# Attention loop and last norm chains reordered in a two-layer spectral kernel on eight cores

## What was changed

In the attention loop `copy_flat` of the next step stands directly behind the filter and ahead of the products; the piecewise sums stand between two head copies, and the last pieces are cut differently (16 to 33 in one for the cross sum, 16 to 28 into a buffer of its own for the energy sum). In the last step `by_mode` makes the turned operand first and the other one in a bank of its own later. One of two clock-keeping matmuls behind the loop goes. In the next stage ScalarE copies a part's forward spectrum ahead of the squares of images, and the two forward transforms of a part are signalled apart. In the last stage the first group's norm chain (table load and root on ScalarE, small operations on VectorE) moves ahead of filters, squares and the copy of quad 6, which passes from ScalarE to VectorE; the first two `add_skip` move behind the second group's chain, the scalings on ScalarE move behind its roots, and two clock-keeping matmuls ahead of the last stage go.

```diff
@@ -308,10 +308,17 @@
...
+    along(bank, pq)
+    return along_turned(turned, pq, rows, cols)
...
+def along(bank, pq):
...
     nc.tensor.matmul(bank[:, 0:at], K("f_re"), pq[0], start=True, stop=False)
-    nc.tensor.matmul(bank[:, 0:at], K("f_im"), pq[1], start=False, stop=True)
+    return nc.tensor.matmul(bank[:, 0:at], K("f_im"), pq[1], start=False, stop=True)
...
+def along_turned(turned, pq, rows, cols):
@@ -1179,6 +1186,7 @@
...
     e_rows, x_rows = keep("e_rows", T), keep("x_rows", T)
+    e_mid, pix_var, mean_sq = keep("e_mid", T), keep("pix_var", T), keep("mean_sq", T)
     e_part, x_part = keep("e_part", T), keep("x_part", T)
@@ -1212,7 +1220,7 @@
...
-        bank = ps[5] if m > 4 and m % 2 else ps[7]
+        bank = (ps[7], ps[5], ps[0])[k] if m == LAST else ps[5] if m > 4 and m % 2 else ps[7]
         return bank[:, k * GCOLS:k * GCOLS + size(m)]
@@ -1272,7 +1280,7 @@
...
-    BY_ACT = (0, 2, 4, 6, 7)
+    BY_ACT = (0, 2, 4, 7)
@@ -1397,19 +1405,24 @@
...
             if m >= 1:
-                pe.wait_ge(conv_ready, m if m < 5 else m - 1)
-                pe.wait_ge(o_sb, m if m < 5 else m - 1)
+                pe.wait_ge(conv_ready, m if m < 5 or m == LAST else m - 1)
+                pe.wait_ge(o_sb, m if m < 5 or m == LAST else m - 1)
             o_bank, y_bank = mode_bank(m, 0), mode_bank(m, 1)
...
                 parts.append((P, T, flat[m % 2][:, P:2 * P], K("same_img")[:, 0:T]))
-            for at, n, sums, unit in parts:
-                nc.tensor.matmul(o_bank[:, at:at + n], sums, unit, start=True, stop=True)
+            if m < LAST:
+                for at, n, sums, unit in parts:
+                    nc.tensor.matmul(o_bank[:, at:at + n], sums, unit, start=True, stop=True)
             for at, n, sums, unit in parts:
...
             last.then_inc(oy_ps, 1)
+            if m == LAST:
+                for at, n, sums, unit in parts:
+                    last = nc.tensor.matmul(o_bank[:, at:at + n], sums, unit, start=True, stop=True)
+                last.then_inc(oy_ps, 1)
@@ -1421,7 +1434,8 @@
...
                 pe.wait_ge(zero_done, 1)
-            pe.wait_ge(o_sb, m + 1)
+            if m < LAST:
+                pe.wait_ge(o_sb, m + 1)
             pe.wait_ge(y_sb, m + 1)
@@ -1464,8 +1478,9 @@
...
                     heads(pe, f)
-        pe.wait_ge(pix_rows_ready, 1)
-        nc.tensor.matmul(base_tot, K("ones"), base_rows[:, :], start=True, stop=True).then_inc(base_in, 1)
+            if m == 5:
+                pe.wait_ge(pix_rows_ready, 1)
+                nc.tensor.matmul(base_tot, K("ones"), base_rows[:, :], start=True, stop=True).then_inc(base_in, 1)
         attend(LAST)
@@ -1474,11 +1489,13 @@
...
         nc.tensor.matmul(conv_tot, K("twos"), e_rows[:, :], start=True, stop=False)
-        keep_clock(ps[6], CLOCK4)
+        pe.wait_ge(conv_done, 2)
+        nc.tensor.matmul(conv_tot, K("twos"), e_mid[:, :], start=False, stop=False)
+        keep_clock(ps[6], 1)
...
         nc.tensor.matmul(cross_tot, K("twos"), x_part[:, :], start=False, stop=True).then_inc(chain_in, 1)
-        pe.wait_ge(conv_done, 2)
+        pe.wait_ge(conv_done, 3)
         nc.tensor.matmul(conv_tot, K("twos"), e_part[:, :], start=False, stop=True).then_inc(chain_in, 1)
@@ -1526,16 +1543,19 @@
...
                 image_sums(0)
-            if s == QUADS + 1:
-                spectral_sums(0)
             if s in part_at:
                 c = part_at[s]
+                parts = [pq4[:, k, images_of(c), :] for k in range(SIDES)]
                 waves4_copied(pe, PARTS[c + 1] // NIM - 1)
...
                     pe.wait_ge(u4_sb, c)
+                along(ps[6], parts).then_inc(fwd4_ps, 1)
+                if s == QUADS:
+                    spectral_sums(0)
+                if c >= 1:
                     pe.wait_ge(v4_sb, c)
-                along_both(ps[6], ps[7][:, 0:columns_of(c)], [pq4[:, k, images_of(c), :] for k in range(SIDES)], P, MF).then_inc(fwd4_ps, 1)
+                along_turned(ps[7][:, 0:columns_of(c)], parts, P, MF).then_inc(fwd4_ps, 1)
@@ -1549,15 +1569,13 @@
...
             nc.tensor.matmul(last_bank[m % 4], K("inv_w"), half4[m % 2], start=True, stop=True).then_inc(out5_ps, 1)
-        pe.wait_ge(v_ready, QUADS - 1)
-        keep_clock(ps[2], CLOCK4)
-        image_sums(1)
         last_rows(0)
...
         last_columns(0)
+        image_sums(1)
         last_rows(2)
+        last_columns(1)
         spectral_sums(1)
-        last_columns(1)
         last_rows(3)
@@ -1583,6 +1601,8 @@
...
             nc.scalar.copy(ysp[:, group(m)], mode_bank(m, 1)).then_inc(y_sb, 1)
+            if m == LAST:
+                act.wait_ge(oy_ps, QUADS + 1)
             nc.scalar.copy(spec_o[:, group(m)], mode_bank(m, 0)).then_inc(o_sb, 1)
@@ -1626,6 +1646,7 @@
...
         def energies_of_last():
+            act.wait_ge(conv1_ready, NPARTS)
             for i in range(PARTS[NPARTS - 1], T):
@@ -1653,30 +1674,30 @@
...
                 nc.scalar.activation(quad(m_img, m), quad(m_img, m), ACT.Gelu).then_inc(m_ready, 1)
+            if s == QUADS:
+                nc.scalar.activation(tiny[:, :], stat[:, 0:1], ACT.Sqrt, scale=0.0)
+                root_of(0, 0)
             if 2 <= s < QUADS + 2:
...
                     copy_waves4(m, nc.scalar.copy).then_inc(rf4_act, 1)
-                if m < QUADS - 2:
-                    square_images(m, 0, NIM)
-            if s == QUADS + 1:
-                nc.scalar.activation(tiny[:, :], stat[:, 0:1], ACT.Sqrt, scale=0.0)
-                square_filtered(2)
-                root_of(0, 0)
             if s in part_at:
                 c = part_at[s]
-                act.wait_ge(fwd4_ps, c + 1)
+                act.wait_ge(fwd4_ps, 2 * c + 1)
                 nc.scalar.copy(VU3[:, :, images_of(c)], ps[6][:, 0:columns_of(c)].rearrange("p (t f) -> p f t", f=MF)).then_inc(u4_sb, 1)
+            if 2 <= s < QUADS:
+                square_images(s - 2, 0, NIM)
             if s in after_at:
...
                 square_images(QUADS - 2, 0, 2)
-        root_of(0, 1)
-        square_images(QUADS - 2, 2, NIM)
-        square_images(QUADS - 1, 0, NIM)
-        square_herm(1)
-        energies_of_last()
+            if s == QUADS + 1:
+                root_of(0, 1)
+                square_images(QUADS - 2, 2, NIM)
+                square_images(QUADS - 1, 0, 1)
+        square_images(QUADS - 1, 1, NIM)
+        square_filtered(2)
@@ -1689,28 +1710,27 @@
...
             nc.scalar.copy(half4[m % 2], ps[m % 2]).then_inc(half5_sb, 1)
-        act.wait_ge(scales, 2)
         last_half(0)
-        skip(0)
+        energies_of_last()
+        square_herm(1)
         last_half(1)
-        skip(1)
         last_half(2)
         root_of(1, 0)
+        act.wait_ge(scales, 2)
+        skip(0)
+        root_of(1, 1)
         last_half(3)
-        skip(2)
-        root_of(1, 1)
-        skip(3)
+        for m in range(1, 4):
+            skip(m)
         act.wait_ge(scales, 3)
         for m in range(4, QUADS):
+            last_half(m)
             skip(m)
-            last_half(m)
...
         link = linker(dve)
-        link(nc.vector.memset(e_rows[:, :], 0.0))
-        link(nc.vector.memset(x_rows[:, :], 0.0))
         link(nc.vector.memset(base_rows[:, :], 0.0))
@@ -1742,11 +1762,6 @@
...
-        def filtered(ms):
...
-            filter_only(ms)
-            cross_only(ms)
@@ -1770,42 +1785,37 @@
...
             link(nc.vector.tensor_copy(herm_sq[:, :], herm_bank[:, 0:T]))
+            link(nc.vector.tensor_copy(xg[0][:, :], herm_bank[:, T:2 * T]))
             link(stt(herm_sq[:, :], herm_sq[:, :], K("half_energy"), herm_sq[:, :], ALU.mult, ALU.mult))
-            link(tt(e_rows[:, :], e_rows[:, :], herm_sq[:, :], ALU.add))
...
-            link(nc.vector.tensor_copy(xg[0][:, :], herm_bank[:, T:2 * T]))
             link(stt(xg[0][:, :], xg[0][:, :], K("half_energy"), xg[0][:, :], ALU.mult, ALU.mult))
...
             link(stt(xg[1][:, :], dc_mix[:, :], K("not_dc"), spec_o[:, 0:T], ALU.mult, ALU.mult))
-            link(tt(x_rows[:, :], x_rows[:, :], xg[1][:, :], ALU.add))
+            tt(x_rows[:, :], x_rows[:, :], xg[1][:, :], ALU.add).then_inc(cross_done, 1)
...
+        def base_moments():
...
+            dve.wait_ge(base_in, 1)
+            link(nc.vector.tensor_copy(mean_sq[:, :], mix_mean))
+            link(tt(mean_sq[:, :], mean_sq[:, :], mean_sq[:, :], ALU.mult))
+            link(stt(pix_var[:, :], pix_tot, 1.0 / PIX, mean_sq[:, :], ALU.mult, ALU.subtract))
...
-        def add_rows(products, part, total, lo, hi, last_done):
...
-            ins = nc.vector.tensor_reduce(part[:, :], products[:, lo * T:hi * T].rearrange("p (f t) -> p t f", t=T), AX.X, ALU.add)
-            if hi == MF:
-                ins.then_inc(last_done, 1)
-                return
-            link(ins)
-            ins = tt(total[:, :], total[:, :], part[:, :], ALU.add)
-            if lo == 16:
-                ins.then_inc(last_done, 1)
-                dve.wait_ge(last_done, 1)
```

(115 more changed lines are left out.)

## The computation

```python
x = x + spectral_conv(group_norm(x), W)             # layer 0, 32 -> 32 channels
xa = group_norm(x)                                  # layer 1: 32 images of 128x128 per core
xn = inorm(xa)
k, q, v = fno(xn, Kcw, Ksw), fno(xn, Qcw, Qsw), fno(xn, Vcw, Vsw)   # 32 heads
av = softmax(q @ k.T / sqrt(64 * 64)) @ v           # attention between the 32 images
p = fno(av, Pcw, Psw)                               # heads mixed back to one channel
a = inorm(p + xa)
m = fno(inorm(a), m0cw, m0sw, inner_norm=True, act=gelu)
m = fno(m, m1cw, m1sw, inner_norm=True)
x = x + inorm(m) + a
```

## Where the time went without the edit

| | before |
|---|---|
| median of 3 runs (lowest to highest) | 425.76 us (425.56 to 428.07) |
| profiled execution: its time, its span on the slowest core | 425.63 us, 423.8 us |
| cores' spans | 420.4 to 423.8 us |
| busy PE / DVE / ACT / POOL | 324.8 / 321.6 / 159.2 / 59.8 us |
| chain that ended last: PE / DVE / issue / ACT | 48% / 30% / 13% / 6% |
| 330 to 345 us: PE / DVE / ACT busy, PEclk | 11.68 / 11.98 / 4.27 of 15 us, 1.00 |
| 345 to 360 us | 13.29 / 11.92 / 4.96 of 15 us, 0.89 |
| 360 to 375 us | 15.00 / 14.57 / 8.82 of 15 us, 1.00 |
| 375 to 390 us | 13.05 / 13.01 / 9.91 of 15 us, 1.00 |
| 390 to 405 us | 12.84 / 11.83 / 10.52 of 15 us, 0.89 |
| 405 to 424 us | 13.05 / 12.86 / 10.14 of 19 us, 0.91 |

### Profiler output for the unedited kernel

The page is one execution under the profiler, slowest core; times in us unless marked ns, Lnnn a source line. Parts: engine busy times, 40 slices in busy tenths (PEclk is TensorE's granted clock), DMA queues, the critical chain, the costliest instruction groups (busy, mean ns, idle before and its releaser), DMA issues.

```text
span 423.8 us, 11178 instructions; the slowest of 8 cores (420.4 to 423.8 us)
## 1 busy us (share of the span) xinstructions
PE 324.8 (77%) x4718; PEld 202.0 (48%) x4718; DVE 321.6 (76%) x679; ACT 159.2 (38%) x488; POOL 59.8 (14%) x53
## 2 busy tenths in 40 slices
PE   0589477545667776876766999899999888998776
PEld 0575233323333444543434577435656555776553
DVE  1769568744478987876779776997788778988885
ACT  2763112111131221222210743665564323576763
POOL 1000000000000000799503800000000000400005
PEclk9999887977788999999998999999999989999899
DMA  8999999999999999999995035400211141000014
GB/s 227 330 340 314 333 343 335 329 327 339 328 332 339 341 337 339 329 334 326 319 315 187 2 95 154 126 29 17 89 66 40 53 118 35 1 2 0 2 49 151
DMA packets 22466, 85.51 MB, mean 202 GB/s; under 512 B 1872, under 2 KB 10192, under 8 KB 14096
## 3 DMA queue, kind: packets, MB, share of 16 engines
q1 hardware_dynamic: 21904, 82.35, 59.0%
q10 hardware_dynamic: 512, 2.45, 1.8%
HBM read 78.50 MB, written 6.29 MB: 200 GB/s over the span
## 4 chain that ended last, share of the span: by engine, by line
PE 48%; DVE 30%; issue 13%; ACT 6%; DMA 2%; SPq 0%; DVEq 0%; ACTq 0%
PE banks L522 14%; PE banks L499 8%; DVE bulk L902 4%; DVE mixed L673 3%; PE banks L925 3%; PE banks L1294 2%; DVE twin L670 2%; DMA xs<-in_x 2%; PE banks L423 2%; ACT bulk L609 2%; PE banks L430 2%; PE banks L489 2%; DVE bulk L2015 2%; PE banks L321 2%; PE banks L963 1%
## 5 line engine op out<-in xcount | busy, mean ns | idle before, releaser
L522 PE MATMUL banks<-bulk 128*32 128x256 f32 x1040 | 78.4, 421 | 56.5 <-issue 31.1
L609 ACT COPY bulk<-banks 64x128 f32<-64x128 f32 x130 | 35.2, 271 | 143.4 <-PE banks L499 142.6
L670 DVE TENSOR_TENSOR twin<-banks,cst 128x512 f32<-128x512 f32 x64 | 44.1, 689 | 52.3 <-PE banks L522 52.0
L522 PEld LDWEIGHTS banks<-bulk 128*32 128x32 f32 x1040 | 33.2, 116 | 87.0 <-issue 41.8
L306 POOL TENSOR_TENSOR bulk<-coef,cst 128x1024 f32<-128x1024 f32 x24 | 47.0, 2001 | 193.0 <-DVE coef L797 170.6
L673 DVE TENSOR_REDUCE mixed<-twin 128x64 f32<-128x512 f32 x64 | 66.9, 1046 | 2.2
L499 PE MATMUL banks<-cst,bulk 128*64 128x128 f32 x520 | 47.4, 308 | 1.0 <-DVE bulk L359 1.0
L499 PEld LDWEIGHTS banks<-cst,bulk 128*64 128x64 f32 x520 | 30.3, 149 | 31.2 <-issue 27.1
L932 ACT COPY bulk<-banks 128x512 f32<-128x512 f32 x45 | 25.1, 591 | 25.1 <-PE banks L925 25.0
L925 PE MATMUL banks<-bulk 32*32 32x256 f32 x1056 | 29.1, 400 | 3.0 <-issue 1.3
L1294 PE MATMUL banks<-cst,bulk 128*64 128x128 f32 x256 | 21.9, 322 | 3.9 <-DVE bulk L2008 2.9
(11 more groups left out here) (351 smaller groups left out, 537.8 us busy)
## 6 DMA issues: line engine op xcount, KB each, us to landing
bulk<-in_w SPq DMA_DIRECT2D x64, 1024.0 KB, 14.9
xs<-in_x SPq DMA_DIRECT2D x4, 512.0 KB, 9.1
g_d<-mixed SPq DMA_DIRECT2D x16, 128.0 KB, 2.6
mixed<-g_d SPq DMA_DIRECT2D x4, 512.0 KB, 4.1
mix_d<-twin SPq DMA_DIRECT2D x8, 256.0 KB, 2.7
mixed<-mix_d SPq DMA_DIRECT2D x4, 512.0 KB, 4.6
out<-bulk SPq DMA_DIRECT2D x8, 256.0 KB, 2.2
bulk<-in_vp ACTq DMA_DIRECT2D x1, 1120.0 KB, 11.8
```

Of the source, the lines that this page charges most:

```text
L522: last = nc.tensor.matmul(bank[32 * q:32 * q + 32, b * KY * T:(b + 1) * KY * T], operands[:, at:at + 4 * KY], weights_of(j)[:, k * KY * T: ...
L609: last = nc.scalar.copy(x_tiles[rows, j % XTILES, :, f, :], spec_bank(j)[rows, 0:2 * PAIRS].rearrange("p (m a) -> p m a", a=2))
L670: tt(t.rearrange("p (s k o) -> p s k o", s=SETS, k=KY), ps[4 + j % 4].rearrange("p (s k o) -> p s k o", s=SETS, k=KY), K("own_ky").unsquee ...
```

## Forecast, written ahead of the run

No engine is full where the change acts; VectorE and TensorE wait for each other, so time saved on their alternating chain counts. 2.5 + 1.7 + 1.5 + 2.0 - 0.7 - 0.5 = 6.5 us: 425.8 becomes 419.3 us, range 416.0 to 423.0.

## On the chip

The edit saved 1.1% of the run time.

The kernel after takes 422.0 us (median of 7 runs, lowest 419.99), the kernel before 426.47 us (7 runs). The ratio of the two is 0.9892, with a 95% interval of 0.987 to 0.9913, which is 4.6 us less (3.7 to 5.5). One execution of the kernel after took 431.46 us, with two cores of one die longer than all others at a lower clock, and is left out of the ratio. The profiled execution took 419.99 us with spans of 415.5 to 418.2 us, against 425.63 us and 420.4 to 423.8 us before.

A forecast was written before the change was run, and what follows sets the result against it.

The forecast's parts named there:

- Faster by over 1%: Whole kernel: the outcome given a chance of 0.77, against 0.19 for within 1% and 0.04 for slower.
- Loop steps: Attention loop: TensorE's 1.21 us wait for the flat copy mostly goes in two last steps, about 0.4 us earlier: 2.5 us.
- Behind the loop: Behind the loop: VectorE's 1.86 us wait shrinks with one clock-keeping matmul less and the turned operand first: 1.7 us.
- Next stage: Next stage: VectorE's 1.12 us wait for a part's copy behind ScalarE's squares, counted for two parts: 1.5 us.
- Last stage: Last stage: earlier first norm chain; VectorE's waits of 0.68 and 1.35 us and two adds moved behind count: 2.0 us.
- Given back by the adds: Last stage: the adds moved behind delay the last spectra and give back about 0.7 us.
- The lower clock: Last stage: without the clock-keeping matmuls the inverse transforms may run at a lower granted clock, charged with 0.5 us.
- The strongest way to a slower kernel: Behind the loop and last stage: fewer fillers leave TensorE at the lower clock, ending at 428 us; slower had chance 0.04.

## Afterwards

### Why the prediction was right in direction and too large in the loop

The forecast was 419.3 us, 6.5 us less than the 425.8 us known then; the kernel took 422.0 us, 4.6 us less than the kernel before (3.7 to 5.5), in the range given. "Faster by over 1%" came by a narrow margin: 1.1% in the middle of an interval from 0.9 to 1.3%.

The main cause of the gain is the new order of the last stage. The first group's norm chain (table load, root, small operations) stands directly behind the last Gelu, the adds behind the second group's chain, and two clock-keeping matmuls are gone. From the last Gelu to the end the mean of the cores fell from 35.9 to 33.7 us: the last reciprocal came 2.9 us sooner behind the last Gelu (19.0 to 16.1 us), and the end gave back 0.8 us (16.8 to 17.6 us). This part alone took 0.9968 of the time of the kernel before (0.9939 to 0.9998), 1.4 us less. The gain is one at TensorE's lower clock: in the old order a stretch of it lengthens this stage on every core, in the new order on almost none. At full clock, by an estimate further down, the two orders take about the same.

The loop with the sums behind it gave 1.8 us by the traces, and alone 1.6 us (ratio 0.9962, 0.9937 to 0.9987). Of the 1.8 us, 0.8 us are the loop on cores at full clock (59.8 us before, 59.0 us after, from the probabilities to the reciprocal), 0.6 us the clock-keeping matmuls at the lower clock, and 0.4 us a stretch at the lower clock at the start of the loop, where three cores had it before and one after. The part copy ahead of the squares gave 1.0 us by the traces, on all cores alike.

- **Loop steps, said to be worth 2.5 us: mis-sized; this is the step that failed.** The prediction took TensorE's wait of 1.21 us for the flat copy out of two steps, and a little out of two earlier ones. The wait went from the first of the two and fell to 0.52 us in the second, but only part of it was time: VectorE's copy then waited 0.49 us for TensorE. And in the last step TensorE reached its last attend while the loads of mixed pixels held the DMA engines, and stood still in the midst of it for 0.3 to 1.1 us. The flat copies of the last two steps were 7.12 us behind those before them in the kernel before (medians of the cores), and 6.58 and 7.48 us in the kernel after. With the loads issued later, and nothing else changed, the last step took 6.33 us on the median core. So the first of these two steps gained 0.55 us, and the last, which would have gained 0.8 us, lost 0.36 us. Of the earlier steps one gained 1.1 us and the next lost 0.6 us. From the probabilities to the last flat copy the sum of the median steps fell from 52.65 to 51.97 us, 0.7 us and not 2.5.
- **Behind the loop, said to be worth 1.7 us: read from a core that was not typical.** The prediction took VectorE's wait of 1.86 us for two clock-keeping matmuls (3.56 us) as one of the kernel. It was one of three cores of eight, on which TensorE ran at the lower clock there (0.54 granted from 347 to 350 us on core 6). On core 0, at the full 2.4 GHz, the two took 1.96 us and the wait was 0.16 us. From the end of the last sum to the reciprocal the mean of the cores fell from 2.1 to 1.5 us. The turned operand first did save 0.63 us ahead of the last sum (4.84 to 4.21 us from the flat copy to it), and the longer sum (1.06 in place of 0.42 us) took exactly that back. With one clock-keeping matmul less alone, and no other change, the kernel took 0.9958 (0.9927 to 0.9988) of the time before, 1.8 us less. Its trace shows 0.5 us at this place, also on the cores that were at the lower clock there; why the time fell by more is open.
- **Next stage, said to be worth 1.5 us: right in kind, 1.0 us in size.** The wait of 1.12 us for ScalarE's part copy is gone. It was there for one part; that for the other was 0.51 us on the core read, and stood behind the last Gelu. The stretch to the last Gelu fell from 36.4 to 35.4 us. That no engine is full where the change acts, as the prediction put it, does not hold for this stage by the rows: TensorE was busy for 15.00 of 15 us from 360 to 375 us, though a busy TensorE may be waiting for data.
- **Last stage, said to be worth 2.0 us: 2.9 us in the mean, about 1.4 us at full clock.** The reciprocal came 2.2 us earlier up to the second group's first reciprocal and 0.7 us more between its two, from which one add of 0.69 us was taken. But the wait of 1.35 us for the second group's sums, which the prediction counted, was the lower clock's doing, as that behind the loop. On core 6 of the kernel before the inverse transforms ahead of these sums took 3.44 us. The kernel with one clock-keeping matmul less behind the loop has the same last stage; on its core 0, at full clock, they took 2.26 us and VectorE did not wait:

```profile
392.54 2.26 PE L1294 MATMUL banks<-cst,bulk 128*64 128x128 f32 x32 [0.71 <-DVE bulk L2008]
...
397.64 0.18 DVE L1961 TENSOR_SCALAR bulk<-banks 128x16 f32<-128x16 f32 x1
```

  On the three cores of that kernel with no lower clock between the last Gelu and the last reciprocal, this stretch took 17.55 us; on all other cores with the old last stage 18.6 to 20.0 us. In the kernel after it took 16.1 us on every core, whether a stretch at the lower clock lay in it (four cores) or not.
- **Given back by the adds, said to be 0.7 us: 0.8 us in the mean, but 1.7 us at full clock.** The agreement is luck. Six of the eight cores had a stretch at the lower clock in the tail (from the last reciprocal to the end) before and took 16.8 to 17.4 us; the two others (0 and 5) took 15.9 us. After, no core has one before the last 3 us, and all take 17.4 to 17.9 us. Timelines of the kernel before, first core 0 and then core 6, with the last reciprocal at 405.98 and 406.42:

```profile
409.38 2.55 PE L1294 MATMUL banks<-cst,bulk 128*64 128x128 f32 x32 [2.24 <-DVE bulk L2008]
...
412.60 6.03 POOL L1341 TENSOR_TENSOR xs<-xs,bulk 128x128 f32<-128x128 f32 x12 [45.76 <-ACT bulk L1684]
```

```profile
409.81 3.30 PE L1294 MATMUL banks<-cst,bulk 128*64 128x128 f32 x32 [2.24 <-DVE bulk L2008]
413.03 4.38 POOL L1341 TENSOR_TENSOR xs<-xs,bulk 128x128 f32<-128x128 f32 x8 [44.63 <-ACT bulk L1684]
...
418.01 1.70 POOL L1341 TENSOR_TENSOR xs<-xs,bulk 128x128 f32<-128x128 f32 x4 [0.60 <-ACT bulk L1684]
```

  GpSimd starts 6.6 us behind the last reciprocal on both, and 8.0 us behind it in the kernel after: the new order delays it by 1.4 us. Adds and finishes between the second group's spectra hold the transform of quad 5 by 0.80 us. With the spectra put first that wait went, but the tail fell only from 17.6 to 17.3 us, as ScalarE's scalings, also moved behind the roots, then held GpSimd. With two scalings moved back alone the tail stayed at 17.6 us. That both together hold it is argued from these two runs and was not tried.
- **The lower clock, charged with 0.5 us: wrong in sign.** The time at the lower clock fell, from 9.4 to 3.5 us in the mean of the cores from the probabilities on, although three clock-keeping matmuls are gone. What is left of it costs little. Windows of the kernel before on core 6 and of the kernel after on core 5 (busy times of PE, PEld, DVE, ACT and POOL, granted clock, DMA share, GB/s):

```profile
397.00:401.00 4.00, 3.96 (x33) 3.54 (x34) 3.76 (x11) 2.79 (x12) 0.00 (x0) 0.57 0.00 0
```

```profile
388.00:392.00 4.00, 3.88 (x10) 2.57 (x12) 3.66 (x17) 2.52 (x16) 0.00 (x0) 0.57 0.00 0
```

  Before, it fell on the inverse transforms, which took 3.44 us for two quads; now it falls, on four of the eight cores, on a part's forward transform (1.08 in place of 0.61 to 0.69 us for a matmul group), behind TensorE's idle time of 1.72 us, and the two inverse transforms take 2.31 us. The strongest way to a slower kernel, TensorE at the lower clock in the pipeline behind the loop, did not come: on no core of the kernel after is there a stretch of it between 293 and 385 us. That the lower clock stays out of the last stage's chain belongs to the last stage's part of the change, as all five profiled kernels with the new last stage show it (39 of 40 cores), and none of the three with the old one. Which piece of it does this, the order or the two clock-keeping matmuls that went, was not separated.

The terms came out at 1.8 us for loop and sums (4.2 said), 1.0 (1.5 said), 2.9 (2.0 said) and -0.8 (-1.2 said with the clock). The sum of the four, 4.9 us, agrees with the measured 4.6 us within its interval. For cores at full clock the same terms are about 0.8, 1.0, 1.4 and -1.7 us, 1.5 us in all. For the last stage this compares 17.55 + 15.9 = 33.5 us with 16.1 + 17.6 = 33.7 us, and it is an estimate, as no core ran the old last stage at full clock from end to end. The rest, some 3.5 us of the 5.1 us that the mean span fell by, is then the lower clock, which the prediction had put on the other side. So the total came into the range in part by luck: waits that were the lower clock's were counted as the kernel's, and a clock that was to cost something gave.

### What to carry to other kernels

Read a wait on every core before counting it: the slowest core's wait may be the clock's doing and no property of the kernel. Compare before and after on cores at the same clock: a mean over cores that differ in it can turn a loss of 1.7 us into one of 0.8 us. When one engine's wait is removed, ask what else happens at the moment to which its work moves; here the gained time brought TensorE to the end of its fetched instructions while bulk loads had the DMA engines. Before small operations are moved behind a chain, follow both rows of work that feed the last stage's slowest helper, as shortening one of two that end together gives nearly nothing.

### What the runs showed of the hardware

- TensorE stopped for 0.3 to 1.1 us in the midst of unrolled matmuls on all eight cores while loads of 512 KB were moving, and not at all when these were issued later. It went on 1.3 to 1.6 us behind the end of a packet of 0.02 MB on the instruction queue, which the loads had held back by about 1 us (3.1 to 3.9 us behind the flat copy in place of 2.2 to 2.5 us). The step got 1.15 us shorter on the median core, and on every core its length exceeds 6.33 us by some 0.4 us more than the stop, so the delay is only partly shown as idle time.
- The same stretch of program ran at the full clock on five cores and at the lower one on three, in one execution. Two matmuls of 512 columns took 1.96 us on the one kind and 3.56 us on the other.
- A stretch at the lower clock lasted 3.4 us in most cases and cost between nothing and 1.7 us, by what TensorE did in it: 1.7 us in the sums behind the loop, 1.0 to 1.5 us in the old tail, nothing where the new last stage has it.
